# Centred ternary weights, single-copy fp32 projections, a shorter root and a new instruction sequence in a three-stage transformer block on eight cores

### What is the reference?

```python
x = x + _L0_xattn_ref(_layernorm(x), ctx_2048, mask, norm_w, wq, wk, wv, wo, wg)
x = x + _L0_attn_ref(_layernorm(x), w_qkv, w_proj, q_gain)
x = x + _L0_ffn_ref(_layernorm(x), w1, w2, w3)

# _L0_xattn_ref: attn = softmax(q k^T / 4, masked context positions at -inf), 16 heads of 16
#                return sigmoid(x @ wg.T) * ((attn v) @ wo.T)
# _L0_attn_ref
qkv = ternary_linear(x, w_qkv)            # 256 -> 384
q, k = rms_norm(q), rms_norm(k)           # per head of 16
q, k = rope(q), rope(k); q = q * q_gain
y = causal softmax attention(q, k, v)     # 16 heads, 4 kv heads
return ternary_linear(rms_norm(y), w_proj)

# _L0_ffn_ref
def act_quant(x):
    scale = 127.0 / clip(max(abs(x)), 1e-5)
    return clip(round(x * scale), -128.0, 127.0) / scale
def weight_quant(w):
    scale = 1.0 / clip(mean(abs(w)), 1e-5)
    return clip(round(w * scale), -1.0, 1.0) / scale
h = silu(bitlinear(x, w1)) * bitlinear(x, w3)   # 256 -> 704
return bitlinear(h, w2)                         # 704 -> 256
```

### What was edited?

- The projected ternary weights of self-attention are centred once: a product with a constant matrix of 1/256 gives their column means, and VectorE subtracts them (step TC). The x that goes into the product is no longer centred.
- The self-attention projections (B_qkv, D_pj) use one fp32 copy of the activations in place of a high part and a remainder.
- The reciprocal root of the q and k norms works straight on the sum of squares, with the constant term as a 17th element; the multiplication with the gains moves to GpSimd (B_yg).
- The mean of the second residual comes from the row sum of the instruction that makes it, the variance from a ScalarE square; the clamp under the maximum is a constant (AM_FLOOR).
- The mask is made on VectorE, two sequences at a time, in bf16.
- The scaling and rounding of the FFN weights move to ScalarE, the clipping stays on VectorE; half of the rounding of the hidden layer (C_q) moves to ScalarE.
- WARM issues 2 products in place of 4, and there are 64 such steps in place of 40; 8 fillers (HEAT) are new at the start. The sequences of all engines, the order of the loads and the PSUM banks are new.

```diff
+AM_FLOOR = CLIP * LN_EPS ** 0.5
...
-        ("KX",), ("VE",), ("Q_h", 0), ("K1", 0, 0), ("Q_q", 0), ("K1", 0, 1), ("K1", 1, 0), ("K1", 1, 1), ("S", 0),
...
+        ("KX",), ("HEAT", 5), ("VE",), ("HEAT", 3), ("Q_h", 0), ("K1", 0, 0), ("K1", 0, 1), ("Q_q", 0), ("K1", 1, 0),
...
+        ("K1", 1, 1), ("S", 0), ("V", 0), ("V", 1), ("S", 1), ("K", 1, 0), ("PT", 0, 0), ("PT", 0, 1), ("K", 1, 1),
...
-        ("C_hT", 1, 0), ("C_hT", 1, 1), ("WARM", 25), ("C_y", 1), ("WARM", 32), ("WARM", 6), ("WARM", 5),
...
+        ("WARM", 20), ("WARM", 1), ("WARM", 41), ("WARM", 55), ("C_hT", 1, 0), ("WARM", 57), ("C_hT", 1, 1),
+        ("WARM", 15), ("C_y", 1), ("WARM", 53), ("WARM", 45), ("WARM", 63),
...
-                elif k == "MB":
-                    g = step[1]
-                    pool.wait_ge(L_mask, 16)
-                    if g >= M_RING:
-                        pool.wait_ge(A_ttr, 4 * (g - M_RING) + 4)
-                    g_.tensor_scalar(mbias[:, g % M_RING, :], mask8[:, g, :], 1.0, -NEG, ALU.subtract, ALU.mult).then_inc(A_mb, 1)
...
+                elif k == "B_yg":
+                    pool.wait_ge(B_nr, 7 * t + 1)
+                    if t == 0:
+                        pool.wait_ge(W_gain, 1)
+                        pool.wait_ge(W_set, 3)
+                    else:
+                        pool.wait_ge(B_srg, t)
+                    g_.tensor_tensor(rt_g[:, :], rt_y[:, :], gainq[:, :], ALU.mult).then_inc(B_yg, 1)
                 elif k == "C_root":
-                    root(n, C_st, N_ST * t + 2, mv2[t][:, 1:2], rv2[t][:, :], sd2[t][:, :], 1.0, LN_EPS, C_v, C_sd, half[:, :])
-                    g_.tensor_tensor(rs2[t][:, :], rv2[t][:, :], halfneg[:, :], ALU.pow).then_inc(C_r, 1)
...
-                    act.wait_ge(F_rnd[j], 2)
-                    sc.activation((w13T[0], w13T[1], w2T)[j][:, :, :].rearrange("p k d -> p (k d)"), fraw[j][:, :],
-                                  ACT.Copy, bias=-MAGIC).then_inc(F_q, 1)
+                    act.wait_ge(F_inv, 2)
+                    act.wait_ge(F_abs, j + 1)
+                    sc.activation(fraw[j][:, :], fraw[j][:, :], ACT.Copy, scale=finv[:, j:j + 1], bias=MAGIC
+                                  ).then_inc(F_rnd[j], 1)
...
-                    copy(xnT[0][t][:, :, :], halves(xb(f"B_xT{t}"))).then_inc(B_xTh, 1)
+                    copy(x1T[t][:, :, :], halves(xb(f"B_xT{t}"))).then_inc(B_xTs, 1)
...
-                    copy(yT[0][t][:, :, :], halves(xb(f"D_yT{t}"))).then_inc(D_yTh, 1)
+                    copy(yT[t][:, :, :], halves(xb(f"D_yT{t}"))).then_inc(D_yTs, 1)
+                elif k == "C_sq":
+                    act.wait_ge(C_st, N_ST * t + 2)
+                    sc.activation(xsq, xf[t][:, :], ACT.Square, accum_out=vs2[t][:, :]).then_inc(C_sq, 1)
...
-                    act.wait_ge(C_hi, 2 * t + 2)
+                    act.wait_ge(C_sc, 3 * t + 3)
+                    sc.activation(hb[t][:, FH:FF], hb[t][:, FH:FF], ACT.Copy, scale=hsc[t][:, :], bias=MAGIC).then_inc(C_hr, 1)
...
+                elif k == "MB":
+                    at = slice(step[1] * MB_W, (step[1] + 1) * MB_W)
+                    dve.wait_ge(L_mask, 16)
+                    v.tensor_scalar(mbias[:, at, :], mask8[:, at, :], 1.0, -NEG, ALU.subtract, ALU.mult).then_inc(A_mb, 1)
...
-                    fr = fraw[j][:, :]
-                    dve.wait_ge(F_inv, 2)
-                    dve.wait_ge(F_abs, j + 1)
-                    v.tensor_scalar(fr, fr, finv[:, j:j + 1], 1.0, ALU.mult, ALU.min).then_inc(F_rnd[j], 1)
+                    q = (w13T[0], w13T[1], w2T)[j][:, :, :].rearrange("p k d -> p (k d)")
                     dve.wait_ge(F_rnd[j], 1)
-                    v.tensor_scalar(fr, fr, -1.0, MAGIC, ALU.max, ALU.add).then_inc(F_rnd[j], 1)
+                    v.tensor_scalar(q, fraw[j][:, :], MAGIC, 1.0, ALU.subtract, ALU.min).then_inc(F_q[j], 1)
+                    dve.wait_ge(F_q[j], 1)
+                    v.tensor_scalar(q, q, -1.0, None, ALU.max).then_inc(F_q[j], 1)
...
-                    dve.wait_ge(B_mv, 2 * n)
-                    v.tensor_scalar(xn[t][:, :], x1[t][:, :], mv1[t][:, 0:1], None, ALU.subtract).then_inc(B_xn, 1)
-                elif k == "B_xT":
-                    dve.wait_ge(B_xTh, n)
-                    if t:
-                        dve.wait_ge(B_qp, t)
-                    split_low(v, xnT[1][t][:, :, :], halves(xb(f"B_xT{t}")), xnT[0][t][:, :, :]).then_inc(B_xTl, 1)
                 elif k == "B_qkv":
                     dve.wait_ge(B_sq, n)
+                    if t == 0:
+                        dve.wait_ge(W_set, 2)
                     v.tensor_reduce(ss[t][:, :], sq[:, :, :], AX.X, ALU.add).then_inc(B_ss, 1)
+                elif k == "TC":
+                    dve.wait_ge(W_ctp, 1)
+                    dve.wait_ge(W_tt, 2)
+                    v.tensor_tensor(wqkvT[:, :, :], wtT[:, :, :], xb("TC")[:, 0:QKV].unsqueeze(1).to_broadcast([P, 2, QKV]),
+                                    ALU.subtract).then_inc(W_ct, 1)
                 elif k == "B_rope":
...
-                    v.tensor_scalar(rt_v[:, :], ss[t][:, :], 1.0 / HD, RMS_EPS_B, ALU.mult, ALU.add).then_inc(B_nr, 1)
-                    dve.wait_ge(B_nr, 9 * t + 1)
-                    v.tensor_scalar(rt_y[:, :].bitcast(I32), rt_v[:, :].bitcast(I32), -0.5, ROOT_BITS, ALU.mult, ALU.add
+                    if t:
+                        dve.wait_ge(B_yg, t)
+                    v.tensor_scalar(rt_y[:, :].bitcast(I32), ss[t][:, :].bitcast(I32), -0.5, ROOT_BITS, ALU.mult, ALU.add
                                     ).then_inc(B_nr, 1)
...
-                    dve.wait_ge(W_gain, 1)
-                    dve.wait_ge(W_set, 3)
-                    v.tensor_tensor(rt_a[:, :], rt_y[:, :], gainq[:, :], ALU.mult).then_inc(B_nr, 1)
-                    dve.wait_ge(B_nr, 9 * t + 9)
-                    v.scalar_tensor_tensor(out=srg[t][:, :], in0=rt_p[:, :], scalar=R[3], in1=rt_a[:, :], op0=ALU.add,
+                    dve.wait_ge(B_nr, 7 * t + 7)
+                    dve.wait_ge(B_yg, n)
+                    v.scalar_tensor_tensor(out=srg[t][:, :], in0=rt_p[:, :], scalar=R[3], in1=rt_g[:, :], op0=ALU.add,
                                            op1=ALU.mult).then_inc(B_srg, 1)
...
-                elif k == "D_yT":
-                    dve.wait_ge(D_yTh, n)
-                    if t:
-                        dve.wait_ge(D_pp, t)
-                    split_low(v, yT[1][t][:, :, :], halves(xb(f"D_yT{t}")), yT[0][t][:, :, :]).then_inc(D_yTl, 1)
                 elif k == "D_pj":
                     dve.wait_ge(D_pp, n)
                     dve.wait_ge(D_yr, n)
                     v.scalar_tensor_tensor(out=x2[t][:, :], in0=xb(f"D_pj{t}")[:, 0:D], scalar=yr[t][:, :], in1=x1[t][:, :],
-                                           op0=ALU.mult, op1=ALU.add).then_inc(D_x2, 1)
+                                           op0=ALU.mult, op1=ALU.add, accum_out=xs2[t][:, :]).then_inc(D_x2, 1)
                     dve.wait_ge(D_x2, n)
-                    norm_stats(N_ST * t, x2[t][:, :], bs2[t], mv2[t], C_st)
+                    v.tensor_scalar(nm2[t][:, :], xs2[t][:, :], -1.0 / D, None, ALU.mult).then_inc(C_st, 1)
                 elif k == "C_xq":
+                    dve.wait_ge(C_st, N_ST * t + 1)
+                    if t:
+                        dve.wait_ge(C_sq, t)
+                    v.tensor_scalar(xf[t][:, :], x2[t][:, :], nm2[t][:, :], None, ALU.add).then_inc(C_st, 1)
                     dve.wait_ge(C_st, N_ST * t + 2)
+                    v.tensor_reduce(am[t][:, :], xf[t][:, :], AX.X, ALU.max, apply_absolute_value=True).then_inc(C_st, 1)
+                    dve.wait_ge(C_st, N_ST * t + 3)
+                    v.tensor_scalar(amc[t][:, :], am[t][:, :], AM_FLOOR, 1.0 / 127.0, ALU.max, ALU.mult).then_inc(C_st, 1)
+                    dve.wait_ge(C_st, N_ST * t + 4)
+                    v.reciprocal(qsc[t][:, :], amc[t][:, :]).then_inc(C_st, 1)
+                    dve.wait_ge(C_st, N_ST * t + 5)
+                    v.tensor_scalar(xr, xf[t][:, :], qsc[t][:, :], MAGIC, ALU.mult, ALU.add).then_inc(C_st, 1)
+                    dve.wait_ge(C_st, N_ST * t + 6)
                     if t:
                         dve.wait_ge(C_xp, t)
-                    v.tensor_scalar(xf[t][:, :], x2[t][:, :], mv2[t][:, 0:1], 1.0 / CLIP, ALU.subtract, ALU.mult).then_inc(C_st, 1)
-                    dve.wait_ge(C_st, N_ST * t + 3)
-                    v.tensor_reduce(am[t][:, :], xf[t][:, :], AX.X, ALU.max, apply_absolute_value=True).then_inc(C_st, 1)
-                    dve.wait_ge(C_st, N_ST * t + 4)
-                    dve.wait_ge(C_sd, n)
-                    v.tensor_scalar(amc[t][:, :], am[t][:, :], sd2[t][:, :], 1.0 / 127.0, ALU.max, ALU.mult).then_inc(C_st, 1)
-                    dve.wait_ge(C_st, N_ST * t + 5)
-                    v.reciprocal(qsc[t][:, :], amc[t][:, :]).then_inc(C_st, 1)
-                    dve.wait_ge(C_st, N_ST * t + 6)
```

(149 more changed lines are left out.)

99 lines of the change are left out of this document (42 added, 57 removed), and 59 rows, old and new, of tables (BANK, SCHEDULE).

### What did one profiled run look like?

One profiled execution on the slowest core, in us unless ns is written; L12 is line 12 of the kernel. 1 busy time (PEld: TensorE's weight loads), 2 busy tenths in 40 slices (PEclk: granted clock), 3 DMA queues, 4 the chain that ended last, 5 costly groups with the idle time before them and its releaser, 6 DMA issues. The chain is left out here.

```text
span 104.3 us, 2907 instructions; the slowest of 8 cores (103.4 to 104.8 us)
## 1 busy us (share of the span) xinstructions
PE 96.4 (92%) x1069; PEld 77.3 (74%) x1069; DVE 80.2 (77%) x260; ACT 66.7 (64%) x170; POOL 45.6 (44%) x77
## 2 busy tenths in 40 slices
PE   5949999999999999979996999997987899989998
PEld 4739998788667796746873899665775787859866
DVE  0044425899999797969999999697998897889951
ACT  3405559999899996988996798343346433018650
POOL 3012068699999549758970206201772002220000
PEclk9995579999999999999999999999999999999999
DMA  1999999997100000000000000000000000000011
GB/s 28 241 281 284 276 288 349 266 333 285 49 3 9 0 0 6 0 0 9 0 0 0 6 0 0 9 0 0 0 6 0 3 0 0 6 0 0 0 39 65
DMA packets 3998, 7.42 MB, mean 71 GB/s; under 512 B 400, under 2 KB 1808, under 8 KB 3984
## 3 DMA queue, kind: packets, MB, share of 16 engines
q1 hardware_dynamic: 3696, 6.71, 21.0%
q10 hardware_dynamic: 288, 0.52, 2.1%
HBM read 6.97 MB, written 0.26 MB: 69 GB/s over the span
## 5 line engine op out<-in xcount | busy, mean ns | idle before, releaser
L1379 PE MATMUL o_ps<-blank 128*128 128x256 bf16 x160 | 20.6, 273 | 0.0
L1379 PEld LDWEIGHTS o_ps<-blank 128*128 128x128 bf16 x160 | 15.0, 98 | 2.2 <-issue 0.2
L599 ACT ACTIVATE pr<-pr,nb 128x257 f32<-128x257 f32 x32 | 16.0, 508 | 0.8 <-DVE nb L779 0.8
L779 DVE CUSTOM_DVE_ANT_0 pr<-x_ps,mbias 128x257 f32<-128x257 f32 x32 | 12.0, 418 | 1.8 <-PE x_ps L1196 1.7
L465 POOL TENSOR_SCALAR mbias<-mask 128x257 f32<-128x257 uint8 x8 | 9.5, 1186 | 0.7
L412 POOL TENSOR_TENSOR cTl<-cx,cTh 128x512 fp32r<-128x512 f32 x6 | 8.4, 1405 | 1.8 <-ACT cTh L525 1.8
L1204 PE MATMUL x_ps<-head,pr 128*128 128x128 f32 x64 | 9.1, 277 | 0.0
L507 POOL TENSOR_TENSOR spread<-rst,tab 128x128 f32<-128x128 f32 x8 | 4.5, 566 | 9.0 <-DVE rst L801 9.0
L1204 PEld LDWEIGHTS x_ps<-head,pr 128*128 128x128 f32 x64 | 7.1, 142 | 1.8 <-issue 1.4
L490 POOL TENSOR_TENSOR qbd<-qT,head 128x128 f32<-128x128 f32 x8 | 5.6, 710 | 5.6 <-ACT qT L525 5.4
L525 ACT ACTIVATE pt<-x_ps 128x512 f32<-128x512 f32 x12 | 6.8, 597 | 1.4 <-PE x_ps L1204 1.4
(11 more groups left out here) (203 smaller groups left out, 242.9 us busy)
## 6 DMA issues: line engine op xcount, KB each, us to landing
cx<-in_ctx SPq DMA_DIRECT2D x8, 256.0 KB, 9.0
fraw<-in_L_ffn_w SPq DMA_DIRECT2D x2, 704.0 KB, 9.1
fraw<-in_L_ffn_w SPq DMA_DIRECT2D x1, 768.0 KB, 12.2
traw<-in_L_attn_w_qkv SPq DMA_DIRECT2D x1, 384.0 KB, 7.5
mask<-in_mask_BxS_bk SPq DMA_DIRECT2D x1, 257.0 KB, 10.0
fraw<-in_L_xattn_wk ACTq DMA_DIRECT2D x1, 256.0 KB, 4.0
xq<-in_x SPq DMA_DIRECT2D x2, 128.0 KB, 7.5
wqT<-in_L_xattn_wq ACTq DMA_DIRECT2D x1, 256.0 KB, 5.6
```

Of the source, the lines that this page charges most:

```text
L599: sc.activation(pr[:, g % P_RING, r, :], pr[:, g % P_RING, r, :], ACT.Exp, bias=nb[:, g, r:r + 1], scale=-1.0, accum_out=st[:, g, r:r + 1] ...
L779: v.tensor_tensor_reduce(out=pr[:, g % P_RING, r, :], in0=xb(f"S{g}", r)[:, 0:LK], in1=mbias[:, g % M_RING, :], scale=1.0, scalar=0.1 * NE ...
L1379: mm(o_ps[:, 0:D], blank[:, 0:P], blank[:, :], start=True, stop=True)
```

### What were the times without the change?

| what | value |
|---|---|
| time, median of 3 runs (lowest to highest) | 107.88 us (107.79 to 107.97) |
| profiled execution: its own time, span of its slowest core | 107.58 us, 104.8 us |
| spans of the 8 cores | 103.4 to 104.8 us |
| page, busy share: TensorE, VectorE, ScalarE, GpSimd | 92%, 77%, 64%, 44% |
| VectorE busy from 20 to 70 us, from 70 to 103 us | 45.44 of 50 us, 27.45 of 33 us |
| ScalarE busy from 20 to 70 us, from 70 to 103 us | 42.31 of 50 us, 13.67 of 33 us |
| mask on GpSimd (L465), 8 operations of 128x257 | 9.5 us, 1186 ns each |
| chain that ended last: it runs back to | 67.69 us, VectorE, combination of tile 1 |

### What was expected?

TensorE and VectorE nearly full to about 68 us, then tile 1's dependent chain: about 4 us from the chain, 0.5 from smaller fillers, 0.5 from early fillers, mask and centring offset; about 5 us, giving 102.8 us (99.5 to 105.5, 8 in 10).

### Did it help?

Run time went down by 2.9%.

The changed kernel takes 104.78 us (median of 4 runs, 104.20 to 105.32), against 107.92 us for the kernel before (median of 4 runs); the ratio is 0.971 with a 95% interval of 0.967 to 0.975. The profiled execution took 105.07 us, with a span of 102.9 us on its slowest core and 99.6 to 102.9 us over the eight; the mean span fell from 104.1 to 101.1 us.

A forecast was written before the change was run, and what follows sets the result against it.

The forecast's parts named there:

- the dependent chain of tile 1: From about 68 us to the end, one chain with fillers in its gaps sets the time; savings together about 4 us.
- statistics and centring: Ahead of the first transpose on tile 1's chain: their removal saves an estimated 0.8 us, 0.43 of it statistics.
- The single fp32 copy: qkv and projection: each loses a 0.43 us subtraction; four 0.31 us split products become two of about 0.41, saving some 0.4.
- the forecast's terms: For the qkv product on the chain: 0.43 us from the subtraction removed and some 0.4 us from TensorE's products.
- The statistics of the second residual: VectorE on the chain: their removal saves 0.43 us, once for each tile, as tile 0's chain is interleaved there.
- The rounding handed to ScalarE: Hidden layer on the chain: one rounding of 0.38 us leaves VectorE, and ScalarE pays elsewhere.
- The two root steps: On tile 1's chain: two root steps of about 0.19 us each are removed.
- Smaller fillers: On the chain: fillers in pairs instead of fours let a ready step start sooner, gaining some 0.5 us.
- The full middle: Up to about 68 us: TensorE and VectorE are both nearly full.
- the mask and the centring of the weights: VectorE's full middle: cost 2.4 and 0.9 us, set against FFN-weight scaling and splits leaving it; GpSimd's 9.5 us become free.
- The early fillers: At the start: new fillers may shorten the idle time before TensorE's full stretch from 10 to 20 us; counted 0.5 us.
- The strongest way to a slower time: VectorE's middle grows by 5 us, fillers absorb the chain's gain, the kernel takes 108.5 us; slower was given 0.06.

### Why was the prediction right, and where its sum was wrong?

The forecast was 102.8 us (99.5 to 105.5), a gain of about 5 us; measured are 104.78 us and a gain of 3.1 us. Direction and range hold, and the place too: it put most of the gain on the dependent chain of tile 1 behind the cross-attention, and 2.15 of the 2.93 us that the cores save in the mean lie there. But the sum was 1.9 us too large, and only the width of the range covers that. Several terms were mis-sized, and one step failed as a mechanism.

**The main cause.** The chain behind the combination of tile 1 got 2.15 us shorter because VectorE has less to do on it, and in the feed-forward steps does it in a better order. The largest step, from x1 to the scaled q and k, fell from 8.52 to 7.35 us. In the kernel before, VectorE's own list set that step: the squares of q and k were ready 0.76 us before VectorE came to sum them. On the way to this sum VectorE gained 0.38 us where x is no longer centred, and 0.69 us where tile 0's statistics and the subtraction for the qkv product are gone; 0.21 us was lost again in the work behind them, and the shorter root brought 0.30 us. That the first transpose starts 0.06 us after x1 instead of 1.13 is what keeps the other path, through transpose and product, from setting the step now: the squares come 0.03 us before their sum. The forecast had estimated 0.8 us for statistics and centring. With both put back ahead of the transpose, and nothing else, the step grew from 7.35 to 8.41 us, and no later step gave anything back; 0.65 us of this is VectorE waiting for the squares. The same edit pays a second time in the middle, which the forecast had not counted: with it undone TensorE waited 1.2 us for tile 0's centring and was idle for 2.32 us between 20 and 66 us, against 1.13 us in the changed kernel and 2.24 us in the kernel before.

**The single fp32 copy was priced as a gain of about 1.7 us on the chain, and gave almost nothing there.** That is the step that failed, twice over. First, its price: the forecast replaced four split products by two fp32 products of 0.41 us. But the row it took that time from counts 4 instructions for the output product of cross-attention in a stretch in which the program issues only two such products: each fp32 product is two instructions. The qkv product of a tile is thus four instructions before and after, and the fp32 ones are slower: 1.54 us from the first start to the last end, against 0.61 and 0.62 us for the two overlapping halves of the split form, which span 1.10 us. From ScalarE's copy to the end of the product it takes 1.62 us with one fp32 copy and took 1.16 us with the split, whose subtraction ran beside the first half. Second, its place: the forecast added TensorE's and VectorE's savings as if both lay on one chain. With the split put back for qkv alone the step grew by 0.08 us, where the forecast's terms ask for 0.8: the squares were then ready 0.44 us early, so that the product's time didn't count, and the subtraction of 0.42 us took 0.23 us of VectorE's list, of which shorter steps behind it made up 0.15. For the second projection there is no run, but the trace has it: from the attention output to the second residual takes 2.63 us instead of 2.45, where 0.8 us less was forecast; from ScalarE's copy to the end of this product it is 1.19 us instead of 1.02. The Trainium skill, "FP8 and Floating Point Precision", section "TensorE Precision Notes", says that true FP32 takes four passes through the array; the trace agrees in direction, with twice the instructions for a product and 1.54 against 1.10 us for the same contraction. The Trainium skill, "TensorE: Matmul & The Clock Gate", section "Weight-path perf modes", says that the fast weight load is not used for FP32; the trace agrees, with 189 ns for a weight load of the projection and 98 ns for one of a filler. A half of the split loads its weights in 188 to 190 ns too, so the load is not what makes the fp32 form slower.

**The small vector steps gave a little less than priced, and the order of VectorE's list gave the rest.** The statistics of the second residual were priced at 0.43 us for each tile; the step from that residual to the rounded FFN input of tile 1 went from 2.82 to 2.14 us. About 0.36 us of it is the statistics and 0.08 us the constant clamp; the rest is that a 0.32 us reduction for tile 0's hidden layer no longer stands inside this chain. The rounding handed to ScalarE was priced at 0.38 us; the step to the rounded hidden layer went from 7.09 to 6.45 us, but the rounding itself takes only 0.18 us less, 0.45 instead of 0.63. Most of the step is order: three small operations on scales (L972 to L976 before) stood between the first gated products of tile 1 and stand ahead of them now, and the first hidden values start 0.46 us after the first gated product instead of 0.90 us. The two root steps were priced at 0.38 us; from the start of the sum of squares to the scaled q and k it is 3.76 us instead of 4.06.

**Smaller fillers were priced at 0.5 us; where it can be read they gave nothing.** From the scaled q and k to the attention output both kernels take 7.02 us: a block of 20 fillers stands there in both. The runs don't separate the size of the fillers elsewhere.

**The full middle.** The forecast took TensorE and VectorE as both nearly full up to 68 us, and set the mask and the centring of the weights against work that leaves VectorE. The centring came as priced (0.95 us against 0.9); the mask took 3.7 us in the mean of the cores, not 2.4, since it often stood waiting beside GpSimd. That cost little, as VectorE has slack there: without any mask the combination of tile 1 ended only 0.57 us earlier although 2.6 us of VectorE work were gone, and with the mask spread over GpSimd it ended 0.24 us earlier. TensorE is idle for only 1.13 of the 46 us from 20 to 66 us, so it is the likely bound of the middle; no run took work from TensorE alone, so this is argued and not shown. The gain of 0.78 us ahead of the combination goes with TensorE's shorter idle time, 1.1 us less than before; how much of that is the new sequence and how much the shorter chain of tile 0 was not separated further. That it lies near the 0.5 us forecast for the early fillers is luck.

**The early fillers were counted at 0.5 us, and no gain is seen.** The granted clock is higher with them, by one execution of each kernel: from 10 to 15 us it is 0.79 in the mean of the cores in the changed kernel, 0.67 without them and 0.64 before, and three of eight cores keep the full 2.4 GHz where one does without. But the combination of tile 1 ends at 68.80 us with them and at 68.70 us without, and the kernel without them took 103.70 us. The changed kernel's slowest core had its load of the value weights only at 9.03 us, fell to the lower clock and began its masked rows at 18.06 us, the last of all.

The strongest way to a slower time, a longer middle on VectorE, did not come about as feared, but the first run with the mask on GpSimd shows how near a longer middle lies: the same work in four large operations at unlucky places of GpSimd's list took 110.13 us. There TensorE waited, and its clock fell as well.

### What carries over to other kernels?

Before a product is priced from a row, divide the row's count by the number of products that the program issues in that stretch: one call can be two instructions, and a split in two short-format halves can be faster than one full product, with its subtraction hidden beside the first half. Before savings on two engines are added, look which of them the next common step waits for: time taken from the path that ends earlier buys nothing. Moving a normalisation's mean into the weights takes work from the vector engine and lets the transpose start at once; the second pays only where the transposed product is what comes last, as in a full stretch where the matrix engine would wait for it. When work moves to another engine, its place in that engine's list can cost more than its duration.

### What did the runs show of the hardware that was not expected?

The same mask operation on VectorE (514 columns, 8-bit to bf16) takes 0.42 us or up to 1.53 us, depending on what GpSimd does beside it. VectorE in the changed kernel, core 5:

```profile
19.11 1.18 DVE L770 TENSOR_SCALAR mbias<-mask 128x514 bf16<-128x514 uint8 x1
...
26.52 1.49 DVE L737 TENSOR_TENSOR tern<-tern,tthn 128x1280 bf16<-128x1280 bf16 x1
27.92 1.51 DVE L770 TENSOR_SCALAR mbias<-mask 128x514 bf16<-128x514 uint8 x1
...
33.72 0.42 DVE L770 TENSOR_SCALAR mbias<-mask 128x514 bf16<-128x514 uint8 x1
```

GpSimd over the same time; from 31.2 to 35.9 us it is idle:

```profile
18.70 1.30 POOL L416 TENSOR_TENSOR cTl<-cx,cTh 128x512 fp32r<-128x512 f32 x1
20.80 1.28 POOL L416 TENSOR_TENSOR cTl<-cx,cTh 128x512 fp32r<-128x512 f32 x1 [0.80 <-ACT cTh L530]
...
26.98 2.16 POOL L416 TENSOR_TENSOR cTl<-cx,cTh 128x512 fp32r<-128x512 f32 x1
...
35.90 0.40 POOL L488 TENSOR_TENSOR qbd<-qT,head 128x128 f32<-128x128 f32 x1 [4.68 <-ACT qT L530]
```

The two engines don't share evenly: the one that starts second waits. The mask that starts at 19.11, inside a context remainder of GpSimd that runs to 20.00, ends at 20.29 and leaves that remainder its usual 1.3 us; the mask that starts at 27.92, inside a remainder that runs to 29.14, ends at 29.43. Both end 0.29 us after GpSimd does, and so do the masks that start inside a remainder on the other seven cores. The other way round, the remainder that starts at 26.98 starts inside VectorE's threshold step, which runs to 28.00, and takes 0.88 us longer than the 1.28 us of an undisturbed one. The Trainium skill, "GPSIMD Engine Reference", section "Specifications", says that the two share their ways into SBUF and contend for some VectorE modes and for VectorE instructions with two SBUF inputs; the trace agrees, with up to 1.09 us more for the mask and 0.88 us more for the remainder.
